# A graph network's first attention pass and column placing without loops, with twelve column steps and no memsets in the first scatter

## The diff under test

The body of A0 is written out without loops on TensorE, VectorE, ScalarE and the transfers' queue, and so is the loop that places the remaining columns. The columns placed in steps of 14 grow from 140 to 168, which leaves 614 for the rest. No memsets follow the stores of the first scatter; the second scatter keeps all of its own.

```diff
-WINDOWS = 10
+WINDOWS = 12
...
-PACED = 620
...
+def pairs_in_line(body):
+
+    for i in range(NP):
+        body(i, slots_of(i))
+
+
+def pairs_next_in_line(begin, body):
+
+    begin(0, slots_of(0))
+    for i in range(NP):
+        body(i, slots_of(i), slots_of(i + 1))
...
-            with sp.Fori(1, NP - 3) as i:
+            for i in range(1, NP - 3):
                 load_a0(i + 2, (0, 1))
                 store_z(i + 1, (0, 1))
                 store_a0(i, (0, 1))
...
             for c in range(EC):
                 scatter(0, c)
-                if c < PACED:
-                    pause(c)
...
             for c in range(EC):
                 scatter(1, c)
-                pause(PACED + c)
+                pause(c)
...
-            pairs(act, body_a0)
+            pairs_in_line(body_a0)
...
-            with dve.Fori(0, NT // 2) as k:
+            for k in range(NT // 2):
                 place_rest(k)
...
-            pairs_next(dve, begin_a0, body_a0)
+            pairs_next_in_line(begin_a0, body_a0)
...
-            pairs(pe, body_a0)
+            pairs_in_line(body_a0)
```

## The computation

```python
edge_index = jnp.stack([src, dst])                 # 100000 edges
xn = _layernorm(x)
x = x + _L0_gnn_ref(xn, edge_index, edge_weight, ...) + _L0_mix_ref(xn[None], ...)[0]
x = x + _L0_ffn_ref(_layernorm(x)[None], ...)[0]   # 32 experts, one per node
xn = _layernorm(x)
x = x + _L1_gnn_ref(xn, src, dst, ...) + _L1_mix_ref(xn[None], ...)[0]
x = x + _L1_ffn_ref(_layernorm(x)[None], ...)[0]   # 6 experts, two per node

# _L0_gnn_ref: a segment sum over the edges, then two matmuls
agg = jax.ops.segment_sum(x[col] * edge_weight[:, None], row, num_segments=N)
out = jax.nn.relu((x + agg) @ W1 + b1) @ W2 + b2

# _L0_mix_ref: linear attention, KV and K.sum over all nodes
Q, K = elu(x @ Wq) + 1, elu(x @ Wk) + 1
KV = einsum('nshd,nshv->nhdv', K, v);  Z = 1 / (einsum('nlhd,nhd->nlh', Q, K.sum(axis=1)) + ATT_EPS)
msg = layernorm((einsum('nlhd,nhdv,nlh->nlhv', Q, KV, Z) * L) @ Wm)
x + layernorm(relu(concat([x, msg]) @ W1) @ W2)
```

## The kernel as it stood

| what | value |
|---|---|
| median of 3 runs | 6488.79 us (6485.36 to 6495.81) |
| the profiled execution | 6496.93 us, span 6495.2 us |
| TensorE granted clock, mean of the core | 0.923 |
| busy share: PE, VectorE, ScalarE, GpSimd | 81%, 53%, 21%, 63% |
| chain that ended last, by engine | PE 64%, POOL 14%, issue 7%, DVE 7%, DMA 5% |
| of the chain, scatter stores (L1036) and their landing | POOL 10%, DMA 4% |
| of the chain, memsets (L1053) | 3% |
| first scatter, start of its first and last store | 59.5 us, 1309.1 us |
| the sorted list read back, in the chain | 1312.38 us |
| first matmul on gathered rows, in the chain | 1327.86 us |

### Its profile

One profiled execution on the slowest core, in us unless ns is written; L12 is line 12 of the kernel. 1 busy time (PEld: TensorE's weight loads), 2 busy tenths in 40 slices (PEclk: granted clock), 3 DMA queues, 4 the chain that ended last, 5 costly groups with the idle time before them and its releaser, 6 DMA issues.

```text
span 6495.2 us, 86312 instructions
## 1 busy us (share of the span) xinstructions
PE 5267.7 (81%) x24677; PEld 4413.3 (68%) x24677; DVE 3418.6 (53%) x9807; ACT 1355.2 (21%) x3062; POOL 4106.0 (63%) x4969
## 2 busy tenths in 40 slices
PE   0165776069999999989999899989998999977893
PEld 0054665047777777777888788878887788865782
DVE  8887666035555555546445544644445544447223
ACT  0021222001111111124223322421113311111340
POOL 6988888765555555588888883046662366646006
PEclk9987888569999999999999999999999999987995
DMA  1022221043333333711001102123332233352324
GB/s 41 7 89 86 64 70 47 1 118 98 98 101 97 97 98 98 94 41 48 17 17 33 41 17 57 49 91 98 95 94 72 77 112 106 106 89 70 97 87 125
DMA packets 319695, 477.79 MB, mean 74 GB/s; under 512 B 98912, under 2 KB 239958, under 8 KB 319374
## 3 DMA queue, kind: packets, MB, share of 16 engines
q0 software_dynamic: 153136, 262.81, 16.2%
q1 hardware_dynamic: 166238, 211.17, 10.6%
HBM read 371.27 MB, written 102.33 MB: 73 GB/s over the span
## 4 chain that ended last, share of the span: by engine, by line
PE 64%; POOL 14%; issue 7%; DVE 7%; DMA 5%; another core or an unknown queue 2%; DVEq 1%; ACT 1%; SPq 0%; ACTq 0%; POOLq 0%
PE bank L2474 16%; PE bank L2485 14%; POOL scratch_sorted L1036 10%; PE bank L2540 6%; PE bank L2715 5%; PE bank L2697 5%; PE bank L2520 5%; DMA scratch_sorted<-sb_FREE 4%; PE bank L2979 3%; POOL sb_rest L1053 3%; PE bank L2840 3%; PE bank L2465 2%; PE bank L3021 1%; DMA sb_rows<-scratch_xn,sb_row_of 1%
## 5 line engine op out<-in xcount | busy, mean ns | idle before, releaser
L1043 POOL DMA_INDIRECT sb_rows<-scratch_xn,sb_row_of x1760 | 1712.9, 973 | 1526.4 <-PE bank L2520 449.7
L1036 POOL DMA_INDIRECT scratch_sorted<-sb_FREE x1564 | 1602.6, 1025 | 355.9 <-issue 278.4
L2485 PE MATMUL bank<-sb_work_FT,sb_W 128*128 128x250 f32 x4400 | 1010.6, 381 | 144.5 <-ACT sb_work_QF L1123 128.0
L2485 PEld LDWEIGHTS bank<-sb_work_FT,sb_W 128*128 128x128 f32 x4400 | 845.9, 194 | 258.9 <-ACT sb_work_QF L1123 131.1
L1123 ACT ACTIVATE sb_HT<-bank,sb_cols 128x250 f32<-128x250 f32 x1333 | 552.5, 467 | 2009.6 <-PE bank L2697 784.6
L2474 PE MATMUL bank<-sb_W,sb_HT 128*125 128x256 f32 x4000 | 895.4, 380 | 3.4 <-ACT sb_HT L1123 3.4
L2474 PEld LDWEIGHTS bank<-sb_W,sb_HT 128*125 128x125 f32 x4000 | 753.8, 188 | 118.7 <-ACT sb_HT L1123 4.2
L2540 PE MATMUL bank<-sb_rows,sb_work_TM 128*125 128x257 f32 x1760 | 471.6, 394 | 217.6 <-DMA sb_rows<-scratch_xn,sb_row_of 198.0
L1053 POOL MEMSET sb_rest<- 128x320 f32 x1402 | 549.1, 392 | 1.0
L1842 DVE TENSOR_TENSOR sb_FREE<-sb_FREE,bank 125x257 f32 x440 | 185.9, 423 | 672.0 <-PE bank L2520 410.6
L2540 PEld LDWEIGHTS bank<-sb_rows,sb_work_TM 128*125 128x125 f32 x1760 | 335.7, 194 | 283.5 <-issue 222.6
(11 more groups left out here) (399 smaller groups left out, 6959.4 us busy)
## 6 DMA issues: line engine op xcount, KB each, us to landing
sb_rows<-scratch_xn,sb_row_of POOLq DMA_INDIRECT x1760
scratch_sorted<-sb_FREE POOLq DMA_INDIRECT x1564
scratch_qT<-sb_work_QF SPq DMA_DIRECT2D x100, 250.0 KB
sb_work_QF<-scratch_qT SPq DMA_DIRECT2D x100, 250.0 KB
sb_work_XC<-in_x SPq DMA_DIRECT2D x50, 250.0 KB
sb_W<-in_L_mix_W SPq DMA_DIRECT2D x9, 1024.0 KB
sb_work_XC<-scratch_zs SPq DMA_DIRECT2D x28, 256.0 KB, 2.6
scratch_ys<-sb_work_KT SPq DMA_DIRECT2D x28, 256.0 KB, 2.0
```

The costliest lines, as they stand in the source:

```text
L1036: nc.gpsimd.indirect_dma_start(out=sorted_d[e], out_offset=bass.IndirectOffsetOnAxis(ap=pos[e][0:n, c:c + 1], axis=0), in_=rec[e][0:n, 2 * ...
L1043: nc.gpsimd.indirect_dma_start(out=rows[:, t % RING, 0:D], out_offset=None, in_=table, in_offset=bass.IndirectOffsetOnAxis(ap=row_of[:, t: ...
L2485: ins = nc.tensor.matmul(dst[:, b, :], w[:, k0 + k, 128 * (b0 + b):128 * (b0 + b) + 128], source[:, k, :], start=(n == 0), stop=(n == 2 * ...
```

## Timing with the edit

The kernel now needs 8.7% more time.

| what | before | after |
|---|---|---|
| median | 6494.7 us (8 runs, 6485.36 to 6500.15) | 7054.25 us (8 runs, 7050.09 to 7062.38) |
| ratio, 95% interval | | 1.0865 [1.0853, 1.0877] |
| span of the profiled execution | 6495.2 us | 7060.8 us |
| TensorE granted clock, mean | 0.923 | 0.888 |
| first matmul on gathered rows | 1327.86 us | 1877.12 us |

A forecast was written before the change was run, and what follows sets the result against it. GpSimd's stream of stores was taken to bound the stage before the first gathers: 738 stores at 1.45 us, then 44 at 1.26 us, end at about 1186 us, some 124 us earlier, giving 6366 us, between 6310 and 6432 us.

The forecast's parts named there:

- GpSimd's stream of stores: Before the first edge gathers: GpSimd's stream, from 59.5 us to about 1310 us, bounds this stage, not B0.
- 1.45 us a store: First scatter beside A0 and B0, without memsets: 1.06 + 0.30 = 1.36 us, plus 0.09 us allowed for landings.
- an end at 1186 us: End of the first scatter: 738 stores until about 1130 us, the other 44 at 1.26 us; some 124 us earlier.
- a B0 that ends at about 1130 us: End of B0 before the first gathers, set at about 1130 us; 738 stores were to fit from 59.5 us until then.
- 1.26 us a store: Pace of 129 stores without memsets in the quiet 163 us, used for the last 44 stores of the first scatter.
- The way that the prediction named for a slower result: First scatter: faster stores crowd loads, land in 7 us, 1.75 us each; end near 1345 us, kernel 6524 us; slower 0.04.
- the twelve steps: Placing of columns: about 13 us more VectorE, 7 us of 156 us less for the rest, placed at about 295 us; no stall.
- written-out loops may shorten A0 a little: A0: taking out its loops may shorten it a little, off the path; no size given.
- everything behind the first gathers shifts with them: Rest of the kernel behind the gathers: everything shifts with them, by some 124 us earlier.

## Looking back

### Why the prediction was wrong

The main cause: taking out the memsets made the first scatter's stores follow one another so closely, one each 1.36 us where it had been 1.66 us, that TensorE, VectorE and ScalarE stalled for as long as the scatter ran beside A0, the first attention pass. A0's additions to the context, which had taken 268 us, took 889 us. With loops and ten steps kept and the memsets alone taken out, the kernel takes 7058.01 us; with everything else of the change kept and the memsets put back, 6513.49 us.

- That GpSimd's stream of stores, and not B0, bounded the stage before the first gathers was right for the kernel before, and so was that the stream would end sooner. The forecast was 1.45 us a store and an end at 1186 us. Measured were 582 stores in the 790 us up to 1130 us, 1.36 us each, and an end at 1135.9 us (GpSimd's next instruction, at 1839.87 us, had 704.0 us of idle time before it). But this was beside engines that stood still for most of the time, so it isn't shown what the stores would take beside a running A0.
- The step that failed is the one that took the end of B0, the second attention pass, as given, "a B0 that ends at about 1130 us". B0 ended at 1839.7 us. The sum priced what the stores would win and nothing that they would do to the engines beside them. In the kernel before, the two kinds of work never met at that pace for long: the 620 stores with memsets lay beside A0 and B0, the stores without them almost wholly behind. The stretch from which 1.26 us a store was read, 1137 to 1300 us, was the one in which nobody else worked, so it could show the stores' own pace and not what that pace costs others.
- The way that the prediction named for a slower result was of another kind and far too small: loads crowded by stores, stores landing in 7 us, 6524 us in all. GpSimd lost 4.5 us to landings in 790 us, and the DMA engines were 6% busy. The loss was in the waits for signals between engines and in the issue of instructions: in the first pair of chunks VectorE started its two additions 17.5 us and 39.9 us after TensorE had ended the matmuls that they waited for.
- That the twelve steps open no stall in the placing of columns was right: up to 300 us GpSimd's waits for VectorE, behind the one for the first columns, came to under 2 us. The three operations that place the remaining columns fell from 155.9 to 140.8 us where 7 us less were forecast, since the compare went from 761 to 541 ns; the last of them was placed at 274 us, not 295.
- That written-out loops may shorten A0 a little was borne out as far as one trace of each can tell: with the memsets in place its additions take 264.2 us, 4.0 us less than with loops. The Trainium skill's page "Runtime: NRT & Kernel Launch" (Instruction fetch mechanics) states that a taken branch can stall the fetch of instructions and that this is one reason why kernels prefer unrolling. The 4.0 us lie that way, but no run here shows that they come from branches. The whole of the change but the memsets came out 0.19% slower [0.10%, 0.29%].
- That everything behind the first gathers shifts with them was right in the main: 549.3 of the 565.6 us by which the span grew were lost by then. The other 16 us weren't followed.

How the memsets help is shown in part. In mean spacing from 340 to 900 us, the kernels line up: with a store each 1.35 us (416 in 560 us), a pair of chunks takes some 200 us (its context begins at 421, 623, 824 and 1026 us in four that follow one another), where 22 us are usual; at 1.43 us (391, memsets of one column) A0's additions take 591 us in all; at 1.66 us (337, full memsets) 264 us; at 4.0 us (139, one store in flight, no memset at all) 252 us. The first row is of the whole change, the second of the kernel with full memsets put back:

```profile
L1048 POOL DMA_INDIRECT scratch_sorted<-sb_FREE x416 | 425.6, 1023 | 135.4 <-issue 130.9 <-DMA scratch_sorted<-sb_FREE 4.5
L1048 POOL DMA_INDIRECT scratch_sorted<-sb_FREE x337 | 358.7, 1064 | 70.7 <-issue 51.5 <-DMA scratch_sorted<-sb_FREE 19.0 <-DVE sb_STATE L1494 0.2
```

So a memset works as spacing, and another spacing does as well for A0. It isn't shown what the stores clog: no view names it, and the profile puts the waits down to "issue" or to something unknown. Where between 1.43 and 1.66 us the harm ends, and whether fewer rows in a store would do, wasn't tried.

With one store in flight all 12512 are there, and with full memsets 10743 (10449 in the kernel before). With memsets of one column there are 4203. After the change there are 3106, of which 2101 lie before 300 us; from 400 to 1000 us there are 734 where 441 stores should have left 7056. So records were lost above all where the engines crawled, and a wait whose signal left no record can't be put down to anyone. Every time here is of an execution whose span and clock were recorded, so it isn't shown whether stores this close hold the engines back when nothing is recorded.

### What to carry to other kernels

An instruction that computes nothing may be spacing; before it is taken out, look at what the other engines would do at the pace that results, and read that pace from a stretch in which they work, not from one in which they are idle. When one engine speeds up, the other branch of a join is not a constant. A fall of busy time on several engines at once, with VectorE's and ScalarE's instructions as long as before and waits for "issue" and "remote", is a reason to look for something that the engines share before the code of the stage that got slower: here the written-out code was not at fault. Where records are missing from the trace in the same stretch, the recording itself stays a suspect.

### What the runs showed of the hardware that was not expected

- At the start of A0 (304 to 330 us), beside stores most of which followed one another at 1.26 us, TensorE did some 40 matmuls at full pace and then took its loads and matmuls one each 1.40 us; VectorE's small operations of the same stretch came 1.40 us apart too (from 316.32 to 323.31 us, six in a row). VectorE's two additions of the first pair of chunks started 22.40 us apart (442.24 and 464.64 us), and a chunk's share of the context on TensorE is 8 loads and 8 matmuls: 16 times 1.40 us. So VectorE went on as late as if each instruction ahead of TensorE's signals had taken 1.40 us, though the trace has all 16 matmuls done in 3.55 us; that the signals came at that pace is worked out from these times and not seen. VectorE alone, while it placed columns up to 274 us, was not held back: its three operations on the remaining columns took less than before, beside stores one each 1.43 us (168 from 60 to 300 us).
- The granted clock fell with TensorE's idleness: 0.54 of full speed from 812 to 1137 us, near the lower of its two levels (1.2 of 2.4 GHz), and 0.79 in the stretch after the stores. Between 305 and 315 us it was 1.00 and a matmul that stood by itself took 0.38 us; from 319 to 326 us it was 0.50 and the same matmuls took 0.58 us.
- GpSimd's memsets had cost VectorE something: its compare of 614 columns took 803 ns beside memsets and 541 ns without, while the scan of as many took 1472 and 1486 ns. The Trainium skill's page "SBUF — State Buffer" (Who interferes with whom) states that such a tensor_scalar may take a pair of ports that VectorE shares with GpSimd, and that the loser waits. The trace agrees for the compare. The page also states that TensorE and ScalarE never wait on anyone for these ports. In the crawl matmuls were longer only with the lower clock (0.58 for 0.38 us) and VectorE's additions not at all (424 ns); all came later, so their stall was of another kind.
